# A two-layer graph network on one core: two of five slot regions numbered during the first layer, their groups' slots made ahead of the block sums, and the first window sums and the load of x moved

### What is the reference?

```python
h = relu(layernorm(x)) @ W                       # layer 0
raw = leaky_relu((h @ a_src)[src] + (h @ a_dst)[dst], 0.2)
e = exp(raw - segment_max(raw, dst)[dst])
alpha = e / max(segment_sum(e, dst), 1e-15)[dst]
x = x + elu(segment_sum(h[src] * alpha[:, None], dst) + bias0)
h = relu(layernorm(x))                           # layer 1
m = edge_weight * (concat([h[src], h[dst]]) @ weight)
x = x + segment_sum(m, src) / max(segment_sum(1, src), 1) + bias1
```

### Which lines change?

There are four parts.

1. The ranks of the last two regions (48 groups) are counted in the last two chunks of layer 0, one or two groups after each window, with PSUM and tiles that the lookups no longer need. They are kept in `place_f`, and the regions' totals in `known`. In layer 1 the marks, the counts and the reading of the counts fall away for these groups, and `rank_group` has six linked steps there in place of eight.
2. In these two regions the slots of the next group are made ahead of the blocks of a step, not behind them, and the blocks are spread over all groups of the region (14 and 20 blocks in 7 and 5 iterations, where they were 17 and 25 in 6 and 4).
3. The sums of chunk 0 start in the middle of the second chunk of lookups, with the softmax steps placed earlier there.
4. x is loaded one block of the program later, its first 28 of 98 row blocks by a DMA of their own; the features wait only for these before their first pair.

```diff
-SEGMENTS = ((0, 0, 0), (1, 0, 7), (2, 1, 9), (3, 2, 17), (4, 3, 25))
+SEGMENTS = ((0, 0, 0, 0), (1, 0, 7, 14), (2, 1, 9, 11), (3, 2, 14, 7), (4, 3, 20, 5))
+AT_ONCE = 3
+NJ = SA[AT_ONCE]
+SLOT_CHAIN = 6
+EARLY_RANKS = [2] * CG + [1] * 8 + [2] * (CG - 8)
...
# x: from the first block of the program to the second
-                act.wait_ge(s_xz, 1)
-                act.dma_start(x_sb[:, 0:NB - 1, :],
+                act.dma_start(x_sb[:, 0:X_FIRST, :],
...
+                act.dma_start(x_sb[:, X_FIRST:whole, :],
...
-                dve.wait_ge(s_x, 32)
+                dve.wait_ge(s_x, 16)
...
# layer 0, VectorE
-                chunk(norm=0, look=1)
-                with dve.Fori(0, NCH - 2) as c:
-                    chunk(add=c, norm=c + 1, look=c + 2)
+                steps([(None, s) for s in range(HALF)], norm=0, look=1, soft_at=EARLY_SOFTMAX_AT)
+                steps([(s, s + HALF) for s in range(HALF)], add=0, look=1)
+                steps([(s if s >= HALF else None, s) for s in range(CG)], add=0, norm=1, look=2)
+                with dve.Fori(0, NCH - 3) as c:
+                    chunk(add=c + 1, norm=c + 2, look=c + 3)
...
+                def mark_early(e):
...
+                    dve.tensor_tensor(early_hot[e % 2], iota_b.unsqueeze(1).broadcast_to([P, GT, NB]),
+                                      bins[:, cols].unsqueeze(2).broadcast_to([P, GT, NB]),
+                                      ALU.is_equal).then_inc(s_oh, 1)
+
+                def rank_early(e):
+                    cols = slice((NJ + e) * GT, (NJ + e + 1) * GT)
+                    dve.wait_ge(s_pk[0], NCH * CG + (e + 1))
+                    dve.wait_ge(s_sel[0], NCH * CG + (e + 1))
+                    first(dve.tensor_tensor(early_ranked, early_hot[e % 2],
+                                            ps_pick[0][:, 0, 0:NB].unsqueeze(1).broadcast_to([P, GT, NB]), ALU.mult))
+                    total = dve.tensor_tensor(early_total, early_total, ps_pick[0][0:1, 1, 0:NB], ALU.add)
...
+                    first(dve.tensor_reduce(early_rank, early_ranked, X, ALU.add))
+                    first(dve.tensor_tensor(place_f[:, cols], place_f[:, cols], early_rank, ALU.add))
+
+                def ranks_early(n):
+                    for e in range(sum(EARLY_RANKS[:n]), sum(EARLY_RANKS[:n + 1])):
+                        if e + 1 < NSG - NJ:
+                            mark_early(e + 1)
+                        rank_early(e)
...
-                chunk(add=NCH - 2, norm=NCH - 1)
-                chunk(add=NCH - 1, between=count_alike)
+                chunk(add=NCH - 2, norm=NCH - 1, between=ranks_early)
+                chunk(add=NCH - 1, between=rank_and_count)
...
# layer 0, TensorE: a group's count, behind the product and the answer of its step
+                def count_early(e):
...
+                    pe.matmul(ps_pick[0][:, 0, 0:NB], con[0:1, C_ONES:C_ONES + P], early_total, start=True, stop=False)
+                    for j in range(GT):
+                        pe.matmul(ps_pick[0][:, 0, 0:NB], below_b, early_hot[e % 2][:, j, :], start=False,
+                                  stop=(j == GT - 1))
+                    for j in range(GT):
+                        mm = pe.matmul(ps_pick[0][0:1, 1, 0:NB], ones_b[:, 0:1], early_hot[e % 2][:, j, :],
+                                       start=(j == 0), stop=(j == GT - 1))
+                    mm.then_inc(s_pk[0], 1)
...
# layer 1, VectorE: rank_group of the last two regions
+                    else:
+                        dve.tensor_scalar(rank, place_f[:, cols], done_f[:, r:r + 1], None,
+                                          ALU.subtract).then_inc(s_slot, 1)
...
# layer 1, VectorE: a step
                                 if ahead:
                                     group_masks(turn, SA[p] + q + 1, i)
-                                    mark(turn, SA[p] + q + 1, i)
-                                for n in () if last else parts(per, QV)[q]:
+                                    if p < AT_ONCE:
+                                        mark(turn, SA[p] + q + 1, i)
+                                if ahead and p >= AT_ONCE:
+                                    rank_group(turn, SA[p] + q + 1, i)
+                                for n in () if last and i >= its else parts(per, QV)[q]:
                                     own_masks(turn, p, i, n)
                                     if n > 1:
                                         add_block(turn, p, i, n - 2)
-                                if ahead:
+                                if ahead and p < AT_ONCE:
                                     rank_group(turn, SA[p] + q + 1, i)
...
# layer 1, TensorE: a step
-                                if not (last and q == QV - 1):
+                                if p < AT_ONCE and not (last and q == QV - 1):
                                     count_group(turn, SA[p] + q + 1, i)
```

More of the change, by code:

```diff
@@ L39 @@
 NC = NB // CB
+X_FIRST = 4 * CB
 CT = 112
@@ L46 @@
 QUESTION_AT = {0: 2, 1: 3, 6: 4, 7: 5, 8: 6}
+HALF = CG // 2
+EARLY_SOFTMAX_AT = (0, 1, 3, 4, 5)
+EARLY_QUESTION_AT = {0: 2, 1: 3, 4: 4, 5: 5, 6: 6}
 EXPONENTIALS_AT = 3
@@ L452, in _ @@
                 sp.wait_ge(s_los, 64)
+            @block.scalar
+            def _(act):
+                whole = NB - 1
+                act.dma_start(x_sb[:, 0:X_FIRST, :],
+                              x[0:X_FIRST * P, :].rearrange("(b p) f -> p b f", p=P)).then_inc(s_x, 16)
+                act.dma_start(x_sb[:, X_FIRST:whole, :],
+                              x[X_FIRST * P:whole * P, :].rearrange("(b p) f -> p b f", p=P)).then_inc(s_xrest, 16)
+                act.dma_start(x_sb[0:N - whole * P, whole, :], x[whole * P:N, :]).then_inc(s_xrest, 16)
             @block.vector
@@ L713, in build @@
         factor = sb(st, "factor", [P, 1])
+        early_hot = [onehot[b][0][:, 0:GT * NB].rearrange("p (j b) -> p j b", b=NB) for b in range(2)]
+        early_ranked = picked[:, 0:GT, :]
+        early_total = picked[0:1, GT, :]
+        early_rank = picked[:, GT + 1, 0:GT]
         ps_pick = [ps(st, f"ps_pick{b}", [P, 4, P]) for b in range(4)]
@@ L995, in softmax, with steps @@
                     yield
-                def chunk(add=None, norm=None, look=None, between=None):
-                    if look is not None:
+                def steps(todo, add=None, norm=None, look=None, soft_at=SOFTMAX_AT, between=None):
+                    if look is not None and todo[0][1] == 0:
                         make_onehots(look, 0)
@@ L1005, in chunk @@
                         next(soft)
-                    for s in range(CG):
+                    for n, (a, s) in enumerate(todo):
                         if look is not None:
@@ L1020, in chunk @@
                         next(soft)
+                def chunk(**of):
+                    steps([(s, s) for s in range(CG)], **of)
                 chunk(look=0)
-                chunk(norm=0, look=1)
-                with dve.Fori(0, NCH - 2) as c:
-                    chunk(add=c, norm=c + 1, look=c + 2)
+                steps([(None, s) for s in range(HALF)], norm=0, look=1, soft_at=EARLY_SOFTMAX_AT)
[3 more added lines that the diff above has]
+                    chunk(add=c + 1, norm=c + 2, look=c + 3)
                 bins_g = bins[:, :].rearrange("p (g j) -> p g j", j=GT)
@@ L1029, in count_alike @@
                 def count_alike(s):
-                    if s == 0:
-                        first(dve.memset(place_f[:], 0.0))
-                    elif s < GT:
+                    if 0 < s < GT:
                         first(dve.tensor_tensor(alike[:, :, 0:GT - s], bins_g[:, :, s:GT], bins_g[:, :, 0:GT - s],
@@ new lines, in ranks_early, with rank_and_count @@
+                def ranks_early(n):
[3 more added lines that the diff above has]
+                        rank_early(e)
+                def rank_and_count(s):
+                    count_alike(s)
+                    ranks_early(CG + s)
+                for b in range(4):
+                    dve.wait_ge(s_sel[b], NCH * CG + 1)
+                first(dve.memset(place_f[:], 0.0))
@@ L1045, in _ @@
+                dve.tensor_copy(iota_b, iota[:, 0:NB])
+                dve.tensor_copy(below_b, con[:, C_TRI:C_TRI + P])
+                dve.tensor_copy(ones_b, con[:, C_ONES:C_ONES + 2])
+                first(dve.memset(early_total, 0.0))
+                mark_early(0)
+                chunk(add=NCH - 2, norm=NCH - 1, between=ranks_early)
+                chunk(add=NCH - 1, between=rank_and_count)
                 first(dve.memset(hi_dst[E % P:P, PADT:PADT + 1], -1.0))
@@ L1096, in spreads @@
                         stage_indices(c * CG + (s + RING - 1), (s + RING - 1) % RING)
-                        if s == EXPONENTIALS_AT:
+                        if s == exponentials_at:
                             exponentials(c + 1)
-                with act.Fori(0, NCH - 1) as c:
-                    blank(act, 0, c * BLANK_L0, BLANK_L0, s_zero)
-                    spreads(c)
```

(86 more changed lines are left out.)

83 lines of the change are left out of this document (39 added, 44 removed).

### What did one profiled run look like?

How to read it: one execution, slowest core, us unless ns; L and a number is a source line. 1 busy time by engine, 2 the same in 40 slices (tenths; PEclk the granted TensorE clock), 3 DMA queues, 4 the chain that set the end, 5 groups by cost and what they waited for, 6 DMA issues and landing times. The chain is left out here.

```text
span 4928.4 us, 106548 instructions
## 1 busy us (share of the span) xinstructions
PE 2842.7 (58%) x24446; PEld 2644.0 (54%) x24446; DVE 2975.6 (60%) x11923; ACT 1779.3 (36%) x5352; POOL 3243.3 (66%) x3185
## 2 busy tenths in 40 slices
PE   2556665556555655332465466665677756766655
PEld 1446665556555555331354365654566756655545
DVE  4798886656665656117555366665566746655546
ACT  1207776656666656563222122222122211111101
POOL 0357777777777777773577777777777765664422
PEclk8778888777777777565666678887788878877876
DMA  5355554444444443223466588886555545544434
GB/s 151 102 142 137 138 140 126 123 122 113 123 122 123 123 118 109 53 52 94 149 204 196 173 242 258 259 246 199 150 167 164 170 120 171 164 121 125 121 116 125
DMA packets 460777, 721.16 MB, mean 146 GB/s; under 512 B 77911, under 2 KB 223827, under 8 KB 460334
## 3 DMA queue, kind: packets, MB, share of 16 engines
q1 hardware_dynamic: 284940, 358.49, 27.5%
q0 software_dynamic: 100480, 208.40, 15.2%
q10 hardware_dynamic: 74962, 149.74, 9.0%
HBM read 439.76 MB, written 278.98 MB: 146 GB/s over the span
## 5 line engine op out<-in xcount | busy, mean ns | idle before, releaser
L1873 POOL DMA_INDIRECT slots<-val,hi_src x1568 | 1634.1, 1042 | 701.2 <-issue 493.6
L777 POOL DMA_INDIRECT gath<-h_table,stage x1568 | 1510.2, 963 | 520.4 <-issue 476.5
L1823 ACT ACTIVATE val<-ps_val,w_lo 128x128 f32<-128x128 f32 x1568 | 431.6, 380 | 1669.0 <-PE ps_val L1735 1355.7
L1141 PE MATMUL ps_w<-spread,gath 128*128 128x128 f32 x3136 | 611.3, 375 | 573.6 <-DMA gath<-h_table,stage 352.4
L1141 PEld LDWEIGHTS ps_w<-spread,gath 128*128 128x128 f32 x3136 | 571.1, 281 | 596.8 <-issue 595.6
L1127 PE MATMUL ps_pick<-tab,onehot 128*128 128x98 bf16 x9408 | 562.1, 227 | 151.6 <-DVE picked L824 122.3
L1080 ACT ACTIVATE spread<-spread,alpha,neg_alpha 128x128 f32<-128x128 f32 x1568 | 624.4, 480 | 25.3
L1127 PEld LDWEIGHTS ps_pick<-tab,onehot 128*128 128x128 bf16 x9408 | 530.7, 110 | 177.8 <-issue 170.9
L1743 PE MATMUL ps_rank<-so_far,con 1*128 1x98 f32 x392 | 109.8, 369 | 758.3 <-DVE bin_hot L1573 757.9
L1074 ACT ACTIVATE spread<-con,shifted 128x128 f32<-128x128 f32 x1568 | 479.4, 388 | 69.9 <-PE ps_w L1141 41.5
L1743 PEld LDWEIGHTS ps_rank<-so_far,con 1*128 1x128 f32 x392 | 75.2, 238 | 792.1 <-issue 792.1
(11 more groups left out here) (285 smaller groups left out, 3719.5 us busy)
## 6 DMA issues: line engine op xcount, KB each, us to landing
lo_rows<-lo_src_flat SPq DMA_DIRECT2D x196, 256.0 KB
lo_rows<-lo_dst_flat SPq DMA_DIRECT2D x196, 256.0 KB
drow<-dst_flat SPq DMA_DIRECT2D x196, 256.0 KB
slots<-zero_rows ACTq DMA_DIRECT2D x40, 1048.0 KB
back<-slots SPq DMA_DIRECT2D x99, 393.0 KB
slots<-zero_rows ACTq DMA_DIRECT2D x45, 786.0 KB
back<-slots SPq DMA_DIRECT2D x102, 327.5 KB
slots<-zero_rows ACTq DMA_DIRECT2D x13, 2096.0 KB, 9.7
```

Of the source, the lines that this page charges most:

```text
L777: pool.indirect_dma_start(gath[:, s, j, :], None, h_table, bass.IndirectOffsetOnAxis(ap=stage[s][:, j:j + 1], axis=0)).then_inc(s_gath[s], 16)
L1141: mm = pe.matmul(ps_w[q][:, 0:W], gath[:, s % RING, j, :], spread[:, q * GT + j, :], start=(j == 0), stop=(j == GT - 1))
L1823: cp = act.activation(val[:, slot, 0:D], ps_val[q][h][:, j, :], ACT.Copy, scale=w_lo[:, bass.ds((first + i * QV) * GT + h * HG + j, 1), 0])
L1873: pool.indirect_dma_start(slots[p], bass.IndirectOffsetOnAxis(ap=idx[q][:, tile:tile + 1], axis=0), val[:, q * GT + tile, :], None).then_i ...
```

### How fast was the old version?

| | before |
|---|---|
| median of 3 runs | 4923.43 us (4916.83 to 4927.55) |
| profiled execution: time, span | 4930.43 us, 4928.4 us |
| mean granted TensorE clock | 0.759 of full speed |
| busy: TensorE, VectorE, ScalarE, GpSimd | 2842.7, 2975.6, 1779.3, 3243.3 us |
| gathers of layer 0 (L777) | 1568, 963 ns each |
| scatters of layer 1 (L1873) | 1568, 1042 ns each |

### Did it help?

Faster: a run takes 3.4% less time than it did.

The changed kernel took 4751.16 us (median of 4 runs, 4748.72 to 4754.48), the kernel before 4920.13 us in the same group: 0.9655 of it, 95% interval 0.9639 to 0.9672, 169 us less.

What follows compares the result with a forecast made beforehand. GpSimd was taken to pace both layers, held in the last two regions, with region 4 staying bound by block sums. Gains of 145 + 22 + 17 - 7 = 177 us gave 4746 us, range 4690 to 4810 us.

Steps and rivals of the forecast that it cites:

- GpSimd sets the pace where nothing holds it: Both layers: GpSimd sets the pace, one indirect DMA per 1.25 us when free; held in the last two regions, 1.8 and 2.1 us.
- about 265: Regions 3 and 4: the most their 224 and 160 scatters could save at GpSimd's free pace, in us.
- 145 us gained in these regions: Last two regions of layer 1: gain taken as 145 us, from 168 us of work removed, less groups that gain nothing.
- 3.5 us of work per group: Last two regions: mark, product, reduction, small steps, links and count wait removed for 48 groups, 168 us in all.
- gain nothing: Last two regions: a few groups ran without blocks and would gain nothing from the moved ranks.
- Slots made ahead of the blocks feed GpSimd earlier: Last two regions: slots ahead also feed GpSimd earlier, but block sums stay and region 4 remains bound; no separate size.
- The moved counting is hidden except for 7 us behind the last windows: End of layer 0: counting costs VectorE about 8 us per two groups, under GpSimd's 10 us step; 7 us lost.
- 22 us from the earlier first sums: Start of layer 0: starting sums half a chunk earlier removes most of GpSimd's 36.9 us idle stall; 22 us gained.
- the second stall that was foreseen: Start of layer 0: a second, shorter stall of GpSimd comes when seven slots are used up; no separate size.
- 17 us from the later load of x: First 60 us: x's 6.4 MB leave them (about 35 us), partly returning in the next block; 17 us gained.
- The strongest way to a slower kernel: Last 28 steps: counts overrun 10 us by some 4 us each, block sums hand nothing back in layer 1; about 5000 us.

### Why was the prediction right, and where its terms were off?

The kernel was forecast at 4746 us and took 4751 us, 0.9655 of the kernel before. The main cause of the gain: in the last two regions of layer 1 GpSimd was held by VectorE and TensorE, and the ranks of 48 groups were taken off these two. With the ranks moved, and beside that only the two parts at the start (the earlier first sums and the later load of x), the kernel took 4774 us, against 4929 us for the kernel before. The two regions took 571.6 us in place of 719.2, and GpSimd's waits for slot indices in region 3 fell from 34.5 to 0.3 us. Spreading the blocks on top brought 38 us more (4736 us). The two parts at the start alone took 4930 us, but with a low clock that is told below. Point by point:

- GpSimd sets the pace where nothing holds it, and regions 3 and 4 are held: right. Their scatters went from 14.1 and 16.3 us per group to 11.3 and 11.7, with 10 us as the free pace. Region 4 stays held, as was forecast: GpSimd is busy for 160.6 of its 234.6 us. (The ceiling of "about 265" adds up to 269 us.)
- 145 us gained in these regions: the two took 719.2 us and then 550.5 us, so the term was 169 us. It was argued from an estimate of 3.5 us of work per group, and moved ranks alone (without spread blocks or slots ahead) left 571.6 us, 148 us less than before, close to the 145. What was missing is the spreading: with the blocks over all groups, and the slots behind the blocks, the regions took 532.9 us, 39 us less, 37 of them in region 4. TensorE's granted clock rose there too, from 0.81 to 0.89, and its share of the 37 us was not separated. With the ranks moved but the blocks not spread, GpSimd issued 31 scatters in the last 39 us of region 3, its own pace, while VectorE was busy for 2.2 us and TensorE for 3.8: the last four groups of a region had no blocks; that they "gain nothing" is the step that failed.
- Slots made ahead of the blocks feed GpSimd earlier: wrong. With the slots of region 4 behind the blocks again the kernel took 4724 us against 4742 on the same chip, and the region 216.3 us against 233.9. Ahead, the next pick mask stands right behind the last block sum and waits about 2 us for a destination row that was asked for only 2 us earlier; behind, the slot chain fills this wait. TensorE's granted clock in the region was also lower with the slots ahead (0.85 against 0.89, and 144.3 us busy against 131.6 for the same 934 matmuls); how much of the 18 us that is was not separated. In region 3, where GpSimd sets the pace, the order changed nothing (315.4 and 315.1 us).
- The moved counting is hidden except for 7 us behind the last windows: the 7.3 us were there, but the rest isn't hidden. The gathers of the last two chunks took 298.3 us in place of 280.9, and 281.7 us in a kernel without moved ranks. GpSimd's 224 gathers in them became longer, by 17.6 us together (231.1 us in place of 213.5), which is the whole growth of 17.4 us. The timeline of the changed kernel shows it:

```profile
1990.64 0.96 DVE L1079 TENSOR_TENSOR picked<-onehot,ps_pick 128x784 f32<-128x784 bf16 x1
1990.67 0.94 POOL L797 DMA_INDIRECT gath<-h_table,stage  x1 [0.30 <-issue]
...
1993.00 0.97 DVE L1071 TENSOR_TENSOR onehot<-wext,bins 128x784 bf16<-128x784 bf16 x1
1993.17 1.63 POOL L797 DMA_INDIRECT gath<-h_table,stage  x1 [0.30 <-issue]
```

  The 70 gathers that overlap a mark (L1071, two inputs in SBUF) last 1.21 us in the mean, the other 154 0.95 us; 33 of the 70 and 1 of the 154 are over 1.1 us. The product at L1079, of the same size but with one input in PSUM, leaves the gathers beside it (27 that overlap no mark) at 0.94 us. The Trainium skill, page "SBUF — State Buffer", section "SBUF: two separate sides", says that GpSimd and VectorE share a pair of SBUF ports, that an operation of VectorE with two SBUF inputs locks them for its whole length against a GpSimd operation that reads SBUF, and that the loser waits. This trace agrees in direction: of the 33 longer gathers beside a mark 26 started while one was running, of the 37 others 11. That the lock is the cause was not tested apart.
- 22 us from the earlier first sums: the first two chunks of gathers took 18.9 us less. The stall of 36.9 us became one of 15.4 us and two of under 2 us, the second stall that was foreseen.
- 17 us from the later load of x: the first gather came 5.7 us earlier (7.5 us when the start was undone in the whole change). The first sum over features started at 84.3 us, where it had been 90.2. The first block of the program became 20.7 us shorter (the second issued its first load at 36.9 us in place of 57.6), not 35. And 15 of these 20.7 us were lost in the second block, where x now loads beside the edge lists: VectorE waited 10.3 us for the destinations, before 2.8, and 5.7 us for the transposed weights, before not at all.
- The strongest way to a slower kernel, that the counts overrun the step of 10 us and the block sums hand nothing back, did not occur: the last two chunks grew by 8.7 us each, not by 56 us.

That the sum came within 5 us was luck in part, since errors cancelled: in the traces layer 1 gave 28 us more than the 145 forecast, chunks 2 to 11 of layer 0 an unforeseen 6 us, the start 14 us less, and the moved counting cost 18 us more.

One thing remains open. With the start's parts alone the first scatter came at 2371.5 us, 30 us earlier than in the first trace of the kernel before, but the kernel ended as late (4929.55 and 4929.22 us). Region 3 took 418.9 us, with the same instructions, at a granted clock of 0.74 where the kernel before had 0.82 and 392 us; TensorE was busy for 293.8 us in place of 264.7. With the blocks spread the clock was 0.82 again, and in the whole change the start is worth 42 us (4783 us without it, 4742 with it; 36 us between the two traces, of which 27 lie at the first gather and in chunks 0 and 1). That the lower clock went with the loss is shown; why the clock fell in that kernel was not found. Of the 98 us that the spreading seemed to bring without moved ranks (4831 us against 4930), some 27 came with the return of this clock.

### What carries over to other kernels?

When an engine is held by two others in part of a loop, look at which steps of that loop carry no work: spreading the held work over them is worth as much attention as removing some (38 us here, for a changed constant). Making a result earlier in an engine's order helps only if its consumer waits for it; here it put the wait for a load ahead of the work that had covered it, and the kernel lost 18 us. A part measured alone can show nothing and still be worth 42 us in the whole, so a part is judged by taking it out of the whole as well.

### What did the runs show of the hardware?

- An indirect DMA of GpSimd that gathers rows takes 0.94 us, and up to 2.08 us beside elementwise operations of VectorE with two inputs in SBUF; one with an input in PSUM leaves it at 0.94 us.
- The granted clock of TensorE over the same 2014 matmuls of region 3 was 0.82 in one kernel and 0.74 in another that differed in layer 1 only by the place of a wait, the constants of the rank's range and three small copies made earlier: 26 us of the region.
- A load of a destination row issued at 4427.13 us was usable by VectorE at 4431.81 us, 4.7 us later.
